# A graph layer and a mixture of experts on 10,000 rows: the first six steps reordered on all engines

## What was changed

- GpSimd: the gathers of blocks 3 and 4 are issued in the fill, behind those of 0 to 2, instead of in steps 0 and 1. In steps 0 to 3 the first residual (x1) comes first instead of late in the step.
- VectorE: steps 0 to 2 get an order of their own (early_step), in which the low part of the turned tile (low1, aL) and the block's statistics stand in front; the one-hots of two pairs of own tiles are made in the fill instead of one, add_sums(1) moves ahead of the steps, and the blocks are prepared a step later by the tables (block 2 in step 1, block 3 in step 2).
- Picks: groups 3 and 4 are picked by TensorE in step 3, group 3 in bank 3 instead of 2; VectorE reads groups 1 and 2 in step 3 and groups 3 and 4 in step 4 (it read 1, 3, 2, 4 in steps 1 to 4). The tile for the picked values has two halves.
- Counts: TensorE sums them in step 3 (was 2), VectorE evaluates them in step 4 (was 3). w2L moves to the start of step 5.
- TensorE: in steps 0 to 5 the edge sums come behind T1, ahead of T3 and T2. In the fill, one turn of W moves ahead of a chunk of the degree products.

```diff
 OWN = 6
...
 PAD_K = 2
-STAGE_AT = {1: 2, 2: 3, 4: 4}
-PREPARE_AT = {0: 2, 1: 3, 3: 4, 5: 5}
-GATHER_AT = {0: 3, 1: 4, 3: 5, 4: 6}
-LOW_AT = {2: 2, 3: 3, 5: 4}
-PICK_BANK = (3, 5, 6, 2, 4)
-PICK_ORDER = (0, 1, 3, 2, 4)
+STAGE_AT = {2: 2, 3: 3, 4: 4}
+PREPARE_AT = {1: 2, 2: 3, 3: 4, 5: 5}
+GATHER_AT = {3: 5, 4: 6}
+LOW_AT = {3: 2, 4: 3, 5: 4}
+PICK_BANK = (3, 5, 6, 3, 4)
 TURN_BANK = (7, 2, 7)
...
 W_ORDER = (3, 0, 1, 2)
...
         fits = sb("fits", [1, 1])
...
         xg = sb("xg", [P, 3, D])
-        deg_at = sb("deg_at", [P, J4, TP])
+        deg_at = sb("deg_at", [P, 2, J4, TP])
         deg_g = sb("deg_g", [P, K + PAD_K])
...
         g_mv = sb("g_mv", [P, 3, 2])
...
                 pool.wait_ge(s_gw, k + 1)
...
+            for k in range(FIRST + 1, 2 * FIRST + 1):
+                gather(Rows(None, k))
             pool.wait_ge(s_first, FIRST)
...
             for c in range(DC):
...
                     if prepared:
...
                                                 ALU.add).then_inc(s_dnow, 1)
+                early = s.known() and s.c < 4
+                if early and s.back(S_W).exists():
+                    residual1(s.back(S_W))
                 if s.back(S_GATE).exists():
...
                 if s.back(S_STATS).exists() or s.back(-2).exists():
...
                     pool.wait_ge(s_dgot, K // J4)
...
                     indices(gathered)
-                if s.back(S_W).exists():
+                if s.back(S_W).exists() and not early:
                     residual1(s.back(S_W))
...
                     gather(gathered)
...
                                   start=(h == 0), stop=(h == 1))
...
-            for c in range(NCH - 1):
+            for c in range(NCH - 2):
                 chunk(c)
...
             turn_w(0)
+            chunk(NCH - 2)
             turn_w(1)
...
             mm(gathered, zeros_b[0:EP, :], zeros_b[0:EP, 0:4 * K], start=False, stop=True).then_inc(s_sums, 1)
...
                 if t.at_least(1):
...
                 if t.known() and t.c < OWN:
-                    pe.wait_ge(s_own, 1 if t.c < 2 else 2)
+                    pe.wait_ge(s_own, 1 if t.c < 4 else 2)
                     for k in range(FIRST):
...
                         for h in range(2):
...
             edge_sums(Tile(None, 0))
-            pick_deg(3)
             pe.wait_ge(s_meanc, 1)
             pe.wait_ge(s_wtH, DC)
+
+            def count_edges():
+
+                pe.wait_ge(s_cnt, 1)
+                for g in range(K // J4):
+                    for j in range(0, J4, 2):
+                        last = mm(bank[3][0:1, COUNTS], ones_b[:], after[:, g, :, j:j + 2], start=(g == j == 0),
+                                  stop=(g == K // J4 - 1 and j == J4 - 2))
+                last.then_inc(s_cnt_sum, 1)
...
                 early = s.known() and s.c < RING
...
                     Wmm(s.back(S_W))
...
                     T1(s)
+                if early and s.back(-1).exists():
+                    edge_sums(s.back(-1))
+                if early and s.c == 3:
+                    pe.wait_ge(s_dread, 2)
+                    pick_deg(3)
+                    pick_deg(4)
                 if early and s.c == S_T3:
                     pe.wait_ge(s_rows, 1)
+                    pe.wait_ge(s_dread, 5)
                 if s.back(S_T3).exists():
                     T3(s.back(S_T3))
-                if early and s.c == S_T2:
-                    pe.wait_ge(s_dread, 4)
                 if s.back(S_T2).exists():
                     T2(s.back(S_T2))
-                if s.back(-1).exists():
+                if early and s.c == 3:
+                    count_edges()
+                if s.back(-1).exists() and not early:
                     edge_sums(s.back(-1))
...
                     Wmm(s.back(S_W))
...
                     F2mm(s.back(S_F2))
...
                     pe.wait_ge(s_w1L, DC)
+                    pe.wait_ge(s_dread, 3)
                 if early and s.c == S_F1 + 1:
-                    pe.wait_ge(s_dread, 5)
+                    pe.wait_ge(s_dread, 4)
                 if s.back(S_F1).exists():
                     F1mm(s.back(S_F1))
-                if early and s.c == 2:
-                    pick_deg(4)
-                    pe.wait_ge(s_cnt, 1)
-                    for g in range(K // J4):
-                        for j in range(0, J4, 2):
-                            last = mm(bank[3][0:1, COUNTS], ones_b[:], after[:, g, :, j:j + 2], start=(g == j == 0),
-                                      stop=(g == K // J4 - 1 and j == J4 - 2))
-                    last.then_inc(s_cnt_sum, 1)
...
                 width = last - first
...
                 dve.wait_ge(s_dsum, g + 1)
-                v.tensor_tensor(deg_at[:, 0:width, :], bank[PICK_BANK[g]][:, first * TP:last * TP].rearrange("p (j n) -> p j n", n=TP),
+                if g >= 2:
+                    dve.wait_ge(s_dgot, g - 1)
+                v.tensor_tensor(deg_at[:, g % 2, 0:width, :], bank[PICK_BANK[g]][:, first * TP:last * TP].rearrange("p (j n) -> p j n", n=TP),
                                 hot_hi[:, 0, g, :, first:last].rearrange("p n j -> p j n"), ALU.mult).then_inc(s_dread, 1)
                 dve.wait_ge(s_dread, reads[0])
-                total = v.tensor_reduce(deg_g[:, g * J4 + first:g * J4 + last], deg_at[:, 0:width, :], AX_X, ALU.add)
+                total = v.tensor_reduce(deg_g[:, g * J4 + first:g * J4 + last], deg_at[:, g % 2, 0:width, :], AX_X, ALU.add)
                 if last == J4:
...
                 else:
...
             shape = [P, OWN, FIRST]
...
                                  cst[:, C_BASE:C_BASE + OWN].unsqueeze(2).to_broadcast(shape), ALU.add))
-            own_onehots(range(0, 1))
+            own_onehots(range(0, 2))
...
             v.tensor_scalar(deg_part[:, 0, :], bank[3][:, 0:TP], 2.0, None, ALU.add).then_inc(s_dpart, 1)
...
             dve.wait_ge(s_root, 1)
...
             low1(Tile(None, 0))
+            add_sums(Tile(None, 1))
             done(v.tensor_tensor(newton[:, 0, :], dis0[:], dis0[:], ALU.mult))
...
+            def count_after():
+                shape = [P, K // J4, TP, J4]
+                v.tensor_tensor(after[:], packed_b[:, 3, :].rearrange("p (g j) -> p g j", j=J4).unsqueeze(2).to_broadcast(shape),
+                                iota4[:, 1:TP + 1, :].unsqueeze(1).to_broadcast(shape), ALU.is_ge).then_inc(s_cnt, 1)
+
+            def early_step(s):
+
+                if s.c > 0:
+                    low1(s)
+                    edge_stats(prepared_in(s, ALL))
+                    edge_mean_var(prepared_in(s, ALL))
+                stats_x(s.back(-2))
+                dve.wait_ge(s_st[0], s.number(3))
+                mean_var(0, s.back(-2))
+                if s.c > 0:
+                    add_sums(s.back(-1))
+                if s.c == 0:
+                    deg_of_rows(0, FIRST, J4)
+                elif s.c == 1:
+                    own_onehots(range(2, 3))
+                    low_w1(range(2))
+                else:
+                    stats_x1(s.back(S_STATS))
+                    mean_var(1, s.back(S_STATS))
+                    low_w1(range(2, DC))
+                    count_after()
+
             def step(s, staging):
-                early = s.known() and s.c < 3
+                if s.known() and s.c < 3:
+                    early_step(s)
+                    return
                 prepared = prepared_in(s, staging)
                 g = s.back(S_GATE)
-                if s.known() and s.c == 3:
+                if s.known() and s.c == 4:
                     counts()
+                elif s.known() and s.c == S_F2:
+                    for c in range(2):
+                        low_w2(c)
                 if g.exists():
...
                     result(s.back(S_OUT))
-                if prepared and not early:
+                if prepared and not s.known():
                     edge_stats(prepared)
-                if s.exists() and not (s.known() and s.c == 0):
+                if s.exists():
                     low1(s)
-                if early:
-                    add_sums(s.back(-1))
-                if s.known() and s.c == 0:
-                    deg_of_rows(0, FIRST, J4)
-                if prepared and early:
+                if prepared and s.known():
                     edge_stats(prepared)
+                if s.known() and s.c == 3:
+                    deg_of_rows(1)
+                    deg_of_rows(2)
                 if prepared:
...
                 if s.back(S_T3).exists():
...
                         window_onehot(s.back(-2))
...
                     hidden(g)
-                if s.back(-1).exists() and not early:
+                if s.back(-1).exists():
                     add_sums(s.back(-1))
-                if s.known() and s.c < PICK_ORDER[-1] + 1:
-                    if s.c == 0:
-                        own_onehots(range(1, 3))
-                        low_w1(range(2))
-                    else:
```

(12 more changed lines are left out.)

## The program it belongs to

```python
# x: 10000 x 512 f32; src, dst: 12500 edges (2500 real ones and 10000 self-loops,
# sorted by dst); further self-loops are appended below
def gnn(x, edge_index, W, b):
    loops = jnp.arange(n)
    row = concatenate([edge_index[0], loops]); col = concatenate([edge_index[1], loops])
    deg = segment_sum(ones, row, n)
    dis = rsqrt(deg)
    norm = dis[row] * dis[col]
    h = x @ W.T + b                                   # W: 512 x 512
    return relu(segment_sum(norm[:, None] * h[row], col, n))

def ffn(x, ...):                                      # 8 experts of width 32, top 2
    gate_logits = x @ Wg + bg
    weights, selected = top_k(gate_logits, 2); weights = softmax(weights)
    comb = sum over the two of weights * one_hot(selected)
    h = relu(einsum('sbd,edf->sbef', x, W1) + b1)
    y = einsum('sbef,efd->sbed', h, W2) + b2
    out = einsum('sbe,sbed->sbd', comb, y)
    hs = relu(x @ Ws1 + bs1)
    return out + 0.5 * (hs @ Ws2 + bs2)

x = x + gnn(layernorm(x), edge_index, W, b)
x = x + ffn(layernorm(x), ...)
```

## Where the time went without the edit

| | before |
|---|---|
| time, median of 3 runs | 675.2 us (673.67 to 675.22) |
| profiled execution: its own time / span | 675.03 us / 672.9 us |
| mean granted TensorE clock | 0.987 |
| TensorE busy (PE) | 632.4 us, 94% |
| VectorE (DVE) | 520.2 us, 77% |
| GpSimd (POOL) | 425.9 us, 63% |
| ScalarE (ACT) | 355.3 us, 53% |

### Profiler output for the unedited kernel

One profiled execution on the slowest core, in us unless ns is written; L12 is line 12 of the kernel. 1 busy time (PEld: TensorE's weight loads), 2 busy tenths in 40 slices (PEclk: granted clock), 3 DMA queues, 4 the chain that ended last, 5 costly groups with the idle time before them and its releaser, 6 DMA issues.

```text
span 672.9 us, 14720 instructions
## 1 busy us (share of the span) xinstructions
PE 632.4 (94%) x3649; PEld 548.0 (81%) x3649; DVE 520.2 (77%) x1640; ACT 355.3 (53%) x738; POOL 425.9 (63%) x1149
## 2 busy tenths in 40 slices
PE   3865889999999999999999999999999999999996
PEld 2744778888888888888888888888888888888884
DVE  8868578887888877888877887788778877887764
ACT  6543456555665555665455554555455545554531
POOL 1447778787888887887755555555555555555552
PEclk9997799999999999999999999999999999999999
DMA  7422334544444445445433343233333432331011
GB/s 191 131 80 79 125 122 158 168 152 141 141 141 141 147 172 165 155 158 166 149 94 94 110 120 99 94 111 113 104 94 109 115 104 94 109 116 59 32 48 50
DMA packets 45867, 79.88 MB, mean 119 GB/s; under 512 B 11191, under 2 KB 11320, under 8 KB 45843
## 3 DMA queue, kind: packets, MB, share of 16 engines
q1 hardware_dynamic: 44082, 73.85, 34.6%
q0 software_dynamic: 1760, 5.77, 2.6%
HBM read 48.29 MB, written 31.31 MB: 118 GB/s over the span
## 4 chain that ended last, share of the span: by engine, by line
PE 56%; POOL 20%; DVE 9%; issue 8%; ACT 3%; DMA 1%; POOLq 1%; DVEq 0%; ACTq 0%; SPq 0%
PE bank L1026 46%; POOL rstd L556 3%; DVE st L1246 3%; PE bank L1064 3%; PE bank L1020 3%; POOL staged L626 3%; POOL both L622 2%; POOL g_roots L545 2%; ACT split L799 2%; PE bank L1011 2%; PE bank L1081 2%; POOL gw L609 1%; POOL scale L562 1%; ACT staged L777 1%; DVE hL L1400 1%
## 5 line engine op out<-in xcount | busy, mean ns | idle before, releaser
L1026 PE MATMUL bank<-wH,split 128*128 128x512 f32 x624 | 211.5, 400 | 0.2 <-issue 0.2
L1026 PE MATMUL bank<-w1H,split 128*128 128x296 f32 x632 | 143.9, 302 | 6.5 <-DVE split L1395 6.0
L1026 PEld LDWEIGHTS bank<-wH,split 128*128 128x128 f32 x624 | 119.3, 191 | 26.0 <-issue 0.9
L827 ACT ACTIVATE w_nat<-both,shift,scale 128x512 f32<-128x512 f32 x79 | 64.4, 816 | 143.4 <-POOL shift L566 143.4
L1026 PE MATMUL bank<-wL,split 128*128 128x512 f32 x312 | 125.1, 401 | 0.0
L1026 PEld LDWEIGHTS bank<-w1H,split 128*128 128x128 f32 x632 | 108.0, 191 | 12.2 <-issue 7.9
L820 ACT ACTIVATE both<-bank,dis 128x512 f32<-128x512 f32 x79 | 54.3, 687 | 104.9 <-PE bank L1026 104.1
L622 POOL TENSOR_TENSOR both<-both,xr 128x512 f32<-128x512 f32 x79 | 102.0, 1291 | 1.4
L614 POOL TENSOR_TENSOR pick<-same,gw 128x16 f32<-128x16 f32 x79 | 17.1, 216 | 115.7 <-DVE same L1424 114.4
L1026 PE MATMUL bank<-w1L,split 128*128 128x296 f32 x316 | 88.7, 300 | 0.0
L1410 DVE COPY lg<-bank 128x8 f32<-128x8 f32 x79 | 13.1, 166 | 87.0 <-PE bank L1026 87.0
(11 more groups left out here) (206 smaller groups left out, 1351.2 us busy)
## 6 DMA issues: line engine op xcount, KB each, us to landing
xr<-in_x_dram SPq DMA_DIRECT2D x78, 256.0 KB, 2.8
out_dram<-both SPq DMA_DIRECT2D x78, 256.0 KB, 2.0
win<-edge_rows SPq DMA_DIRECT2D x73, 258.0 KB, 2.8
edge_rows<-staged SPq DMA_DIRECT2D x18, 516.0 KB, 2.7
w_nat<-in_L_gnn_W_dram SPq DMA_DIRECT2D x1, 1024.0 KB, 5.5
edge_rows<-first_rows SPq DMA_DIRECT2D x2, 512.0 KB, 5.4
w_nat<-in_L_ffn_W_dram SPq DMA_DIRECT2D x4, 128.0 KB
w_nat<-in_L_ffn_W_dram SPq DMA_DIRECT2D x1, 512.0 KB, 5.9
```

Source lines behind the costliest of these rows:

```text
L827: nc.scalar.activation(z1[:, q, :], x1[:, t.c % RING, :], ACT.Identity, bias=shift[:, 1, q:q + 1], scale=scale[:, 1, q:q + 1]).then_inc(s_ ...
L1026: last = mm(out, l, r, start=(i == 0), stop=(i == len(groups) - 1))
```

## Expected

TensorE was taken as the limit from about 89 us, so gains could come only in steps 0 to 5, chains through all engines. Terms 7 - 2 + 2 = 7 us gave 668.2 us, range 663.5 to 673.5.

## Measured

The edit saved 0.51% of the run time.

The changed kernel took 669.81 us (median of 4, 669.49 to 672.71) against 674.58 us for the kernel before on the same chip: a ratio of 0.9949, 95% interval 0.9926 to 0.9971. The profiled execution was the slowest of its four, 672.71 us with a span of 670.7 us, so its trace shows less gain (2.2 us of span) than the medians do (4.8 us).

The account below looks back on a forecast made before the run.

Parts of the forecast that it names:

- 7 us at the product of tile 2: TensorE's product of tile 2 was to start near 47 us instead of 54.24, 7 us earlier.
- 4.3 us for the gather: VectorE's wait for the gather of block 3 was to vanish: 4.3 of the 7 us at tile 2.
- 2.7 us for the order: Putting aL first on VectorE was to give 2.7 of the 7 us at the product of tile 2.
- 2 us charged for the picks and counts ahead of the first expert product: Picks and counts return on VectorE in steps 3 and 4, ahead of bL and the gate: a loss of 2 us.
- 2 us more for the clock and the fill: A shorter time at the lowered clock and 0.3 us in the fill: together a gain of 2 us.
- Carried unchanged into the loop: The summed gain of 7 us from steps 0 to 5 was to reach the loop undiminished.
- the risk that was named as the other side: VectorE's picks, counts and w2L in steps 3 to 5 delay bL and gate 9 us, giving 677 us; slower 0.05.

## Looking back

### Why the prediction held, and where its steps were off

**The main cause of the gain is the earlier issue of the gathers of blocks 3 and 4.** Before, GpSimd issued that of block 3 in step 0, at 45.79 us, and VectorE stood 4.3 us until it had landed. With both issued in the fill, as the only edit to the kernel before, the time fell by 4.4 us (0.9946) and, beside the changed kernel on one chip, by 4.6 us (0.9928 against 0.9947): all that the whole change gave, or more. All the reordering without the earlier gathers gave 0.9989 (0.9971 to 1.0006), which is not clear of no gain. What isn't shown is that the gathers are worth as much within the new order: the whole change measured 0.9949, 0.9984 and 0.9947, and the second of these lies beside the reordering alone.

The starts of five products in single traced executions, in us:

| kernel | product of tile 2 | first expert product | second expert product | second expert layer | step 6 |
|---|---|---|---|---|---|
| before | 54.24 | 65.64 | 77.64 | 86.37 | 92.15 |
| gathers alone | 50.64 | 61.89 | 72.62 | 81.18 | 86.96 |
| orders alone | 47.25 | 62.34 | 74.16 | 83.62 | 89.41 |
| changed, first trace | 47.25 | 60.67 | 71.44 | 83.04 | 90.07 |
| changed, second trace | 48.43 | 61.84 | 72.97 | 82.41 | 88.19 |

**The time and the direction.** Forecast 668.2 us (663.5 to 673.5) and faster; measured 669.81 us. Later medians of the same kernel were 672.7 and 671.1 us. The forecast gain of 7 us (675.2 to 668.2) was too large: measured were 1.3 to 4.8 us. The range of 10 us holds all three, so the hit alone says little for the sum; in it a term that failed is partly hidden.

**7 us at the product of tile 2: right in size, wrong in its split.** It moved from 54.24 to 47.25 us. The split was told as 4.3 us for the gather and 2.7 us for the order. Alone, the gathers gave 3.6 us there, and the orders alone all 7.0 us: with the statistics of block 3 moved back to 47.07 us, even a gather issued at 42.02 us has landed in time, so each part takes away the same wait. What the early issue adds to the new order is another thing, room on GpSimd: a gather occupies it for 1.05 us ahead of the residual and the norms, and without that the first expert product comes 1.7 us earlier (62.34 to 60.67).

**2 us charged for the picks and counts ahead of the first expert product: right.** That product moved 5.0 us (65.64 to 60.67), so 2.0 us were lost. From the product of tile 2 to it there lie 11.4 us before and 13.4 us after the change, and 11.6 us with the reading of the two picks moved out of the way. The chain ahead of the picks is as long as before: from the start of ScalarE's normalised x1 to the low part of tile 3 it is 2.7 us before and 2.6 us after. The changed kernel's rows:

```profile
52.43 0.81 ACT L831 ACTIVATE w_nat<-both,shift,scale 128x512 f32<-128x512 f32 x1 [3.94 <-POOL shift L565]
...
55.02 0.69 DVE L1405 TENSOR_TENSOR split<-bank,split 128x512 fp32r<-128x512 f32 x1 [3.22 <-ACT split L803]
...
56.35 0.49 DVE L1287 TENSOR_TENSOR deg_at<-bank,both 128x320 f32<-128x320 f32 x1
...
57.79 0.48 DVE L1290 TENSOR_REDUCE deg_g<-deg_at 128x4 f32<-128x320 f32 x1
...
59.87 0.66 DVE L1410 TENSOR_TENSOR split<-bank,split 128x512 fp32r<-128x512 f32 x1
```

The picks stand between the low part of tile 3 (55.02) and bL (59.87), for which TensorE waits 5.9 us instead of 3.2; ahead of them VectorE is idle for 3.2 us.

**2 us more for the clock and the fill: this term failed.** The mean granted clock from 45 to 92 us was 0.82 before and 0.82, 0.89 and 0.82 in three executions of the changed kernel (0.93 and 0.89 in two with the gathers alone, in the first of which TensorE gained 1.3 us between the first two expert products, at full clock where it had been at half). In the changed kernel's first trace TensorE is idle from 54.8 to 60.7, and the granted clock falls to half near 57.5 and comes back near 64; behind the wait for the next tile's bL it is at half again from 71 to 74.5, and behind the late wait for hL a third time, from about 81 to 88, over the second expert layer: 3.3 us from the start of its first product to the end of its last instead of 1.9. The kernel before had three such stretches too. In the second trace, with the wait for hL at 1.8 us, the last stretch was absent. The Trainium skill ("TensorE: Matmul & The Clock Gate", "HAM oscillation — how this bites in real kernels") describes the same thing, waits between groups of products that send the clock back to its lower level again and again; the trace agrees, with 0.74 of full clock in 54 to 61 us and 0.57 in 82 to 89 us. For the fill 0.3 us of gain were counted. The sums that it ends in came 0.5 us earlier at best and 1.5 us later at worst, by the length of the load of W (5.5 to 8.0 us), since the first turn of W now stands ahead of the fourth chunk of the degree products; with only this order put back the sums came 1.0 us earlier, of which nothing was left at step 6 (88.10 against 88.19 us).

**"Carried unchanged into the loop": the loop itself does so (580.7 and 580.6 us from step 6 to the end), but steps 3 to 5 did not.** In the first trace the lead fell from 6.2 us at the second expert product to 3.3 us at the second expert layer and 2.1 us at step 6. Here the risk that was named as the other side came in part: work of VectorE holds back the gate. It read the logits of tile 1 at 79.15 us, 4.6 us after their product ended at about 74.6; ScalarE, in order, waited 5.1 us for the gate's top values before it could form hH, and TensorE 4.2 us for hL. Two picks and w2L stand ahead of the logits, but they do so in the second trace as well, where the wait for hL was 1.8 us, and before the change one pick and w2L stood there, with a wait of 1.1 us. Behind the second expert product the logits were read after 7.7 us in the first trace and after 5.1 us in the second. Three rows make up these 2.6 us: a longer wait for the window of edge rows (1.06 us instead of 0.17), a small multiplication beside an addition of GpSimd (1.26 us instead of 0.19), and w2L (2.55 us instead of 1.89):

```profile
72.36 0.35 DVE L1392 TENSOR_SCALAR hot<-cst,win 128x128 fp32r<-128x128 f32 x1 [1.06 <-DMA win<-edge_rows]
...
72.98 1.28 POOL L602 TENSOR_TENSOR w<-w_part,w_nat 123x512 fp32r<-123x512 f32 x1
...
73.06 1.26 DVE L1454 TENSOR_TENSOR g<-g3v,g 128x40 fp32r<-128x40 f32 x1
```

With w2L moved to step 2 the logits were read at 75.60 and the wait for hL was 1.8 us; as that is also the wait with w2L in place in three traces, moving it isn't shown to have done it. With the gathers alone the wait was 1.1 us and step 6 began 3.1 us sooner than in the first trace (86.96 against 90.07).

**What stays open.** No gain from the new orders is seen in the side by side, and the 1.2 us that they seem to cost are not clear of its intervals. The changed kernel's executions spread over 5 us, and they do so with the clock: the seven with a mean granted clock of 0.989 or more took 669.0 to 671.2 us, the eight with 0.985 or less 671.3 to 674.0 us. The ten executions of the orders alone had 0.980 to 0.985, the ten of the gathers alone 0.99 or more in seven. Which waits decide it from one execution to the next isn't shown; the three traces of the changed kernel (0.987 twice, 0.990) are too few.

### What to carry to other kernels

First take out the one wait that has no work to fill it, here a load issued where its consumer needs it, and measure that alone before anything is reordered; it may be the whole gain. A reordering that brings one product forward by 3 us is worth only what is left at the first point where the stages run without gaps, so compare starts there, after each in-order engine of the chain has been followed. Two parts that take away the same wait don't add up: here each alone removed the wait for the gather. Trace one kernel more than once before an instruction is blamed: the wait of 4.2 us was there in two executions of the changed kernel and gone in the third. Where nothing else forces it, keep a wait for a large load out of the way of work that doesn't need the load.

### What the runs showed of the hardware

The two subtractions of w2L took 1.28 us where GpSimd ran only short operations, and 2.55 us (1.95 for the first, 0.68 for the second) where a 1.29 us addition of GpSimd over 128 x 512 elements began 0.1 us behind the first of them; with the gathers alone, beside two of GpSimd's additions, 2.98 us. One of GpSimd's additions there took 1.74 us; their median is 1.29 us. A multiplication on VectorE over 128 x 40 elements took 0.19 us in one execution and 1.26 us in another, where an addition of GpSimd of 1.28 us had begun 0.1 us ahead of it. The Trainium skill ("SBUF — State Buffer", "Who interferes with whom") says that a VectorE instruction with two inputs in SBUF contends with a GpSimd instruction that reads SBUF, and that the port pair they share is locked by one of them at a time. The trace agrees: the subtractions have both inputs in SBUF, and 2.55 us are about 1.28 plus 1.29.

The load of W (1 MB, issued at 2.16 us in the traces of before and after) took from 5.5 to 8.0 us from one execution to the next.
